# Routed experts: 24 groups of 256 token slots and 8 of 128, in turns of three and one, instead of 32 groups of 256

## The edit

There are still 32 groups and 32 loads of weights, but every fourth group has 128 slots: 7,168 slots instead of 8,192. An expert with n 128-slot halves takes n // 2 groups of 256, in order from the front; where n is odd, the last half goes to a small group, handed out from the end. Large groups that are left over may serve no one. `run_experts` takes three large groups and one small one in each turn; in the small one the matmuls up have 128 columns, the Gelus are 128 wide, and there is one pass down and not two. The first two groups of a turn, in buffers 0 and 1, are followed by the third in buffer 0 and the small one in buffer 1. The zeroing of `expert_in` has 7 transfers of 1 MB instead of 8. The chain on VectorE that works out the slots has more small steps.

```diff
 GM = 256
-NG = 2 * N // GM + NX
-NSLOT = NG * GM
+NS = NX
+NBIG = 2 * N // GM
+NG = NBIG + NS
+NSLOT = NBIG * GM + NS * P
...
+            link(dve.tensor_scalar(upto[:], cum[:, :, NT - 1], float(P - 1), None, ALU.add))
+            link(dve.tensor_copy(ngi[:, 0], upto[:]))
+            link(dve.tensor_scalar(ngi[:, 0], ngi[:, 0], P.bit_length() - 1, None, ALU.arith_shift_right))
+            link(dve.tensor_scalar(ngi[:, 1], ngi[:, 0], 1, None, ALU.arith_shift_right))
+            dve.tensor_copy(halves[:], ngi[:, 0])
+            link(dve.tensor_copy(pairs[:], ngi[:, 1]))
+            link(dve.scalar_tensor_tensor(out=odd[:], in0=pairs[:], scalar=-2.0, in1=halves[:], op0=ALU.mult, op1=ALU.add))
...
+            link(dve.tensor_tensor(late[:], pos[:], edge[:].unsqueeze(2).broadcast_to([P, NX, NT]), ALU.is_ge))
+            dve.tensor_tensor(late[:], late[:], shift[:].unsqueeze(2).broadcast_to([P, NX, NT]), ALU.mult)
...
-    gt = GM // P
+    gt = (2, 2, 2, 1)
+
+    def where(i, v):
+
+        if v < 3:
+            return i * 3 + v, (i * 3 + v) * GM, 2
+        return i + NBIG, i * P + NBIG * GM, 1
...
+            for b in range(2):
+                sp.sem_inc(stored[b], 16)
+                load(0, b)
+            with sp.Fori(0, NS - 1) as i:
+                for v in range(4):
+                    save(i, v)
+                    load(i + v // 2, (v + 2) % 4)
...
             def body(i, more):
-                for b in range(2):
-                    g = i * 2 + b
-                    pe.wait_ge(loaded[b], (i + 1) * 64)
+                for v in range(4):
+                    b, g, width = v % 2, i * 4 + v, gt[v] * P
+                    pe.wait_ge(loaded[b], (i * 2 + v // 2 + 1) * 64)
                     pe.wait_ge(kept, g + 2)
                     for f in range(fb):
 
                         pe.wait_ge(shaped, g * fb + f + 1 - before(f, 3, fb) + CREDIT)
                         for k in range(DC):
-                            last = pe.matmul(up_ps[:, f % 3, 0:GM], w1[:, b, k, f * P:(f + 1) * P], xt[:, b, k, :], start=(k == 0), stop=(k == DC - 1))
+                            last = pe.matmul(up_ps[:, f % 3, 0:width], w1[:, b, k, f * P:(f + 1) * P], xt[:, b, k, 0:width],
+                                             start=(k == 0), stop=(k == DC - 1))
                         last.then_inc(up, 1)
...
-                    for j in range(gt):
-                        pe.wait_ge(out_made[1 - b], i + 1)
+                    for j in range(gt[v]):
+                        pe.wait_ge(out_made[1 - b], i * 2 + v // 2 + 1)
...
-                        act.activation(hid[:, f, :], up_ps[:, f % 3, 0:GM], ACT.Gelu, bias=b1[:, b, f:f + 1]).then_inc(shaped, 1)
+                        act.activation(hid[:, f, 0:width], up_ps[:, f % 3, 0:width], ACT.Gelu, bias=b1[:, b, f:f + 1]).then_inc(shaped, 1)
```

More of the change, by code:

```diff
@@ L1645 @@
 GM = 256
-NG = 2 * N // GM + NX
-NSLOT = NG * GM
-assert NG % 2 == 0
+NS = NX
+NBIG = 2 * N // GM
+NG = NBIG + NS
+NSLOT = NBIG * GM + NS * P
+HALVES = NSLOT // P
+assert (2 * N + NX * (P - 1)) // P <= HALVES and GM == 2 * P and NBIG == 3 * NS and NSLOT % (8 * P) == 0
 def route_and_share(nc, c, acc, degree, xnt, x, xn, router, weights, loads, best, slots, expert, rows):
@@ L1686, in route_and_share @@
         cum = m.sb("pl_cum", [P, NX, NT])
-        ng1, ng2, cumg, base, gid = (m.sb("pl_" + n, [P, NG]) for n in ("ng1", "ng2", "cumg", "base", "gid"))
-        ngi = m.sb("pl_ngi", [P, NX], I32)
+        upto, halves, pairs, odd, cum_pairs, cum_odd, edge, base, shift, odd_gid, beyond = (
+            m.sb("pl_" + n, [P, NX]) for n in ("upto", "halves", "pairs", "odd", "cum_pairs", "cum_odd", "edge", "base", "shift",
+                                               "odd_gid", "beyond"))
+        gid, index = (m.sb("pl_" + n, [P, NG]) for n in ("gid", "index"))
+        back = m.sb("pl_back", [P, NX])
+        ngi = m.sb("pl_ngi", [P, 2, NX], I32)
         pos = m.sb("pl_pos", [P, NX, NT])
@@ L1693, in route_and_share @@
         less = m.sb("pl_less", [P, NG, NX])
+        odd_less = m.sb("pl_odd_less", [P, NX, NX])
+        late = m.sb("pl_late", [P, NX, NT])
         hid = m.sb("ff0_hid", [P, fb, chunk])
@@ L1890, in _ @@
                                         tot[:].rearrange("p e t -> p (e t)"), 0.0, ALU.mult, ALU.add))
[L1891 to L1895, removed]
@@ L1896, in _ @@
-            link(dve.tensor_tensor(base[:, 0:NX], cumg[:, 0:NX], ng2[:, 0:NX], ALU.subtract))
-            link(dve.tensor_scalar(base[:, 0:NX], base[:, 0:NX], float(GM), None, ALU.mult))
+            link(dve.tensor_scalar(upto[:], cum[:, :, NT - 1], float(P - 1), None, ALU.add))
+            link(dve.tensor_copy(ngi[:, 0], upto[:]))
+            link(dve.tensor_scalar(ngi[:, 0], ngi[:, 0], P.bit_length() - 1, None, ALU.arith_shift_right))
+            link(dve.tensor_scalar(ngi[:, 1], ngi[:, 0], 1, None, ALU.arith_shift_right))
@@ new lines, in _ @@
+            dve.tensor_copy(halves[:], ngi[:, 0])
+            link(dve.tensor_copy(pairs[:], ngi[:, 1]))
+            link(dve.scalar_tensor_tensor(out=odd[:], in0=pairs[:], scalar=-2.0, in1=halves[:], op0=ALU.mult, op1=ALU.add))
+            dve.tensor_tensor_scan(cum_pairs[:], c.ones[:, 0:NX], pairs[:], 0.0, ALU.mult, ALU.add)
+            dve.tensor_scalar(edge[:], pairs[:], float(GM), None, ALU.mult)
+            link(dve.tensor_tensor_scan(cum_odd[:], c.ones[:, 0:NX], odd[:], 0.0, ALU.mult, ALU.add))
@@ new lines, in _ @@
+            dve.tensor_tensor(base[:], cum_pairs[:], pairs[:], ALU.subtract)
+            link(dve.tensor_tensor(shift[:], odd[:], cum_odd[:], ALU.subtract))
+            dve.tensor_scalar(base[:], base[:], float(GM), None, ALU.mult)
+            link(dve.tensor_scalar(shift[:], shift[:], float(P), float((HALVES - 1) * P), ALU.mult, ALU.add))
+            link(dve.tensor_tensor(shift[:], shift[:], edge[:], ALU.subtract))
+            link(dve.tensor_tensor(shift[:], shift[:], base[:], ALU.subtract))
@@ L1899, in _ @@
             link(dve.tensor_tensor(pos[:], cum[:], tot[:], ALU.subtract))
-            link(dve.tensor_tensor(pos[:], pos[:], base[:, 0:NX].unsqueeze(2).broadcast_to([P, NX, NT]), ALU.add))
             link(dve.tensor_tensor(pos[:], pos[:], place_ps[:, 0:NT * NX].rearrange("p (t e) -> p e t", e=NX), ALU.add))
+            link(dve.tensor_tensor(late[:], pos[:], edge[:].unsqueeze(2).broadcast_to([P, NX, NT]), ALU.is_ge))
+            dve.tensor_tensor(late[:], late[:], shift[:].unsqueeze(2).broadcast_to([P, NX, NT]), ALU.mult)
@@ L1902, in _ @@
+            link(dve.tensor_tensor(pos[:], pos[:], base[:].unsqueeze(2).broadcast_to([P, NX, NT]), ALU.add))
+            link(dve.tensor_tensor(pos[:], pos[:], late[:], ALU.add))
             for n in range(2):
@@ L1909, in _ @@
             dve.tensor_copy(slots[:], row[:]).then_inc(placed, 1)
-            link(dve.tensor_tensor(less[:], cumg[:, 0:NX].unsqueeze(1).broadcast_to([P, NG, NX]),
-                                   c.iota[:, 0:NG].unsqueeze(2).broadcast_to([P, NG, NX]), ALU.is_le))
-            link(dve.tensor_reduce(gid[:], less[:], AX.X, ALU.add))
+            dve.tensor_copy(index[:, 0:NBIG], c.iota[:, 0:NBIG])
+            for j in range(0, NS, 2):
+                dve.memset(index[:, NBIG + j:NBIG + j + 2], float(NBIG + j // 2))
+            link(dve.tensor_scalar(back[:], c.iota[:, 0:NX], -1.0, float(NS - 1), ALU.mult, ALU.add))
+            link(dve.tensor_tensor(less[:], cum_pairs[:].unsqueeze(1).broadcast_to([P, NG, NX]),
+                                   index[:].unsqueeze(2).broadcast_to([P, NG, NX]), ALU.is_le))
+            dve.tensor_reduce(gid[:], less[:], AX.X, ALU.add)
+            link(dve.tensor_tensor(odd_less[:], cum_odd[:].unsqueeze(1).broadcast_to([P, NX, NX]),
+                                   back[:].unsqueeze(2).broadcast_to([P, NX, NX]), ALU.is_le))
+            link(dve.tensor_reduce(odd_gid[:], odd_less[:], AX.X, ALU.add))
+            dve.tensor_scalar(beyond[:], gid[:, NBIG:NG], float(NX), None, ALU.is_ge)
+            link(dve.tensor_tensor(odd_gid[:], odd_gid[:], gid[:, NBIG:NG], ALU.subtract))
+            link(dve.tensor_tensor(odd_gid[:], odd_gid[:], beyond[:], ALU.mult))
+            link(dve.tensor_tensor(gid[:, NBIG:NG], gid[:, NBIG:NG], odd_gid[:], ALU.add))
             dve.tensor_scalar(expert[:], gid[:], float(NX - 1), None, ALU.min)
@@ L1954, in run_experts, with load @@
         b2 = m.sb("x_b2", [P, 2, D])
-        xr = m.sb("x_xr", [P, 2, gt, D])
+        xr = m.sb("x_xr", [P, 2, 2, D])
         xt = m.sb("x_xt", [P, 2, DC, GM])
         hid = m.sb("x_hid", [P, fb, GM])
-        y = m.sb("x_y", [P, 2, gt, D])
+        y = m.sb("x_y", [P, 2, 2, D])
         turn = m.ps("x_turn", [P, DC, GM])
         up_ps = m.ps("x_up", [P, 3, 512])
-        down_ps = m.ps("x_down", [P, gt, 512])
+        down_ps = m.ps("x_down", [P, 2, 512])
         @block.sync
         def _(sp):
-            def load(b, g):
```

(79 more changed lines are left out.)

## The program it belongs to

```
shared = gelu(x @ W1s + b1s) @ W2s + b2s
rw = softmax(x @ Wr)                      # 8 experts
topw, topi = top_k(rw, 2)
topw = topw / sum(topw)
mask = sum(one_hot(topi, 8) * topw[..., None], axis=-2)
h = gelu(einsum('bsd,edf->bsef', x, W1p) + b1p)     # 256 -> 1024, per expert
priv = einsum('bsef,efd->bsed', h, W2p) + b2p       # 1024 -> 256, per expert
return shared + einsum('bsed,bse->bsd', priv, mask)
```

## The kernel as it stood

| | us |
|---|---|
| time before, median of 3 runs (3123.8 to 3129.41) | 3125.5 |
| span of the profiled execution | 3122.1 |
| TensorE matmul busy in the span | 2437.5 (78%) |
| x_up matmuls of the routed experts (L2010, 1,024 instructions) | 227.9 |
| x_down matmuls of the routed experts (L2021, 1,024 instructions) | 229.6 |
| Gelu of the routed experts on ScalarE (L2040, 256 of 128x256) | 121.1 |
| issues of W1 and W2 for the routed experts | 32 of 1,024 KB each |

### Its profile

The page is one execution under the profiler, slowest core; times in us unless marked ns, Lnnn a source line. Parts: engine busy times, 40 slices in busy tenths (PEclk is TensorE's granted clock), DMA queues, the critical chain, the costliest instruction groups (busy, mean ns, idle before and its releaser), DMA issues. The chain is left out here.

```text
span 3122.1 us, 44085 instructions
## 1 busy us (share of the span) xinstructions
PE 2437.5 (78%) x12032; PEld 1808.1 (58%) x12032; DVE 1410.9 (45%) x3370; ACT 1080.1 (35%) x2815; POOL 1372.3 (44%) x1391
## 2 busy tenths in 40 slices
PE   3899457667669989999994788887655987875996
PEld 3465234444447768888873455554554765654675
DVE  6555356666673200000006211223577665555767
ACT  2422234444432112232222444335302654442320
POOL 1122477777710230000005777777450777775300
PEclk8999777878879899999997899888855999998998
DMA  5256444444410035566544433333293333333001
GB/s 194 91 172 200 139 111 114 118 115 114 113 43 1 34 115 176 178 195 192 177 153 126 139 105 106 106 105 106 72 320 117 100 104 103 102 103 118 30 1 42
DMA packets 241516, 370.86 MB, mean 119 GB/s; under 512 B 65485, under 2 KB 171545, under 8 KB 241308
## 3 DMA queue, kind: packets, MB, share of 16 engines
q0 software_dynamic: 63632, 179.42, 19.6%
q1 hardware_dynamic: 147200, 157.34, 16.0%
q10 hardware_dynamic: 30476, 31.66, 3.0%
HBM read 306.69 MB, written 61.61 MB: 118 GB/s over the span
## 5 line engine op out<-in xcount | busy, mean ns | idle before, releaser
L1135 POOL DMA_INDIRECT ag_rows<-rows,e_bsrc x392 | 390.6, 996 | 244.5 <-SPq L1146 116.4
L1353 POOL DMA_INDIRECT at_rows<-values,e_brow x392 | 389.4, 993 | 139.8 <-issue 92.0
L2563 POOL DMA_INDIRECT cm_rows<-rows,e_bsrc x392 | 371.6, 948 | 140.0 <-issue 92.3
L1429 PE MATMUL at_part<-at_msg,x 128*128 128x265 f32 x880 | 277.7, 461 | 87.9 <-DVE at_msg L1584 51.6
L2643 PE MATMUL cm_part<-cm_rows,cm_one 128*128 x880 | 265.7, 441 | 96.7 <-SPq L2570 78.8
L1160 PE MATMUL banks<-ag_msg,ag_one 128*128 128x258 f32 x880 | 241.6, 410 | 98.5 <-DVE ag_msg L1192 54.6
L2643 PEld LDWEIGHTS cm_part<-cm_rows,cm_one 128*128 128x128 f32 x880 | 173.9, 214 | 181.0 <-issue 160.4
L2084 POOL DMA_INDIRECT je_y<-expert_out,slots x50 | 47.7, 954 | 522.5 <-POOLq L75 507.2
L1429 PEld LDWEIGHTS at_part<-at_msg,x 128*128 128x128 f32 x880 | 184.0, 225 | 158.8 <-DVE at_msg L1584 80.6
L1160 PEld LDWEIGHTS banks<-ag_msg,ag_one 128*128 128x128 f32 x880 | 167.8, 200 | 157.9 <-DVE ag_msg L1192 71.3
L2765 DVE TENSOR_TENSOR h<-h,cm_part 128x256 f32 x220 | 92.2, 419 | 360.2 <-PE cm_part L2643 330.1
(11 more groups left out here) (614 smaller groups left out, 4114.6 us busy)
## 6 DMA issues: line engine op xcount, KB each, us to landing
x_w<-in_L_ffn_W1p SPq DMA_DIRECT2D x32, 1024.0 KB
x_w<-in_L_ffn_W2p SPq DMA_DIRECT2D x32, 1024.0 KB
values<-p_hv ACTq DMA_DIRECT2D x25, 1088.0 KB, 4.9
p_brow<-local_row SPq DMA_DIRECT2D x44, 320.0 KB, 3.8
xn_acc<-local_row SPq DMA_DIRECT2D x44, 320.0 KB, 5.6
xn_acc<-low_row SPq DMA_DIRECT2D x49, 256.0 KB
expert_in<-z_z POOLq DMA_DIRECT2D x8, 1024.0 KB
x_xr<-expert_in SPq DMA_DIRECT2D x32, 256.0 KB, 2.7
```

Source lines behind the costliest of these rows:

```text
L1135: pool.indirect_dma_start(rows[:, b % slots, k, :], None, table, bass.IndirectOffsetOnAxis(index[:, k, b:b + 1], 0)).then_inc(gathered[b % ...
L1353: pool.indirect_dma_start(rows[:, b % RING, k, :], None, table, bass.IndirectOffsetOnAxis(e.block_row[:, k, b:b + 1], 0)).then_inc(gathere ...
L1429: last = pe.matmul(part[:, n % deep, 0:wide], one[:, n // U % 2, k, n % U, :], msg[:, n % 4, k, :], start=(k == 0), stop=(k == K2 - 1))
L2563: pool.indirect_dma_start(rows[:, b % SLOTS, k, :], None, table, bass.IndirectOffsetOnAxis(e.block_src[:, k, b:b + 1], 0)).then_inc(gather ...
```

## On the chip

About level: a run takes 0.27% less time than it did.

| | before | after |
|---|---|---|
| median of 10 runs, us | 3127.14 | 3118.17 |
| lowest and highest, us | 3123.8 to 3130.71 | 3113.96 to 3122.89 |
| span of the profiled execution, us | 3122.1 | 3120.3 |
| start of the stage's first x_up to start of its last, us | 455.7 | 453.9 |
| start of the last x_up to the first gather behind the stage, us | 19.5 | 12.1 |

The ratio of the times is 0.9973, 95% interval 0.9964 to 0.9982: 9 us faster, a good third of the 24 us that were forecast.

The account below looks back on a forecast made before the run. TensorE was taken to bound the expert stage; 21 us from seven turns and about 6.5 from the last small group made 27, less 3 allowed, net 24: 3125.5 - 24 = 3101.5 us, range 3088 to 3117.

Parts of the forecast that it names:

- TensorE bounds the expert stage: Expert stage: a group takes 14.64 us, 7.07 up and 7.17 down, each starting as the one before ends.
- The reload would be complete 11.6 us after the group ahead ended: Each turn's first large group: small group's period about 11.6 us, not 8, saving 3 us in seven turns, 21 us.
- The clock after the wait: Expert stage: waiting may lower the clock, as in the first group, 8.73 us up instead of 7.07 after 7.61 us idle.
- a way to the other side: Expert stage: reloads over 14.64 us and seven low-clock starts, 1.7 us each, give about 3130 us; chance of slower 0.04.
- 3 us for the clock and for VectorE together: Whole kernel: allowance of 3 us in all against the 27 us saved in the expert stage.
- The longer chain on VectorE: Before the scatter: more small VectorE steps cost perhaps 1 to 2 us; only tiles waiting for VectorE could pay.
- The scatter had slack: Before the expert stage: GpSimd's last work ended near 1130, the stage started after 1150, so the scatter has slack.
- The last small group: End of the expert stage: it waits for no load behind it and saves about 6.5 us.

Follow-up runs that it names:

- the filling: Changed kernel with 13 float32 128-column matmuls put behind the small group of each of the first seven turns: 3108.19 us, ratio 0.9941 to the kernel before.

## Review

### Why the prediction was wrong

Main cause, outright: the weights for the group behind a small one are reloaded while the small group computes, and they take longer than it does. So TensorE waits about 3.6 us in each of seven turns, and around its next start its granted clock falls to 0.50, so that the first x_up after it (the first matrix product of the next group) takes 8.8 to 10.2 us and not 7.07. That gives back 13.7 of the 15.2 us that these seven small groups save by taking 12.47 us and not 14.64. With 13 matmuls of no use put into the wait, the clock stayed at 1.00 in all seven turns, that x_up took 7.17 us each time, and the kernel was 10 us faster by the ratios, with the reload as late as before. What the change still earns, 9 us as measured, is above all its last group, which no reload follows (7.3 us).

Point by point:

- TensorE bounds the expert stage, and a small group is too short to hide a whole reload, so TensorE waits behind it: right. Its own work is about 8.9 us, and it took 12.47 us. When x_up was let go as soon as W1 and b1 had landed, the period fell to 9.09 us and the kernel's time to 3082.8 us.
- The reload would be complete 11.6 us after the group ahead ended, for a gain of 21 us in seven turns: it was 12.47 us in the mean and 13.1 us in two turns, with waits of 3.1 to 4.4 us, and the gain was 15.2 us. The figure came from one reload of the kernel before, where the DMA engines fell silent 11.2 to 11.4 us after the group's end. Over fourteen of its reloads that time was 11.2 to 13.2 us, about 12.1 in the mean, so the one taken was among the shorter ones. The longest had a thin tail, as behind the group that ended at 1515.30 us (kernel before, stretches of 1 us: length, busy time of PE, PEld, DVE, ACT, POOL, granted clock, DMA share, GB/s):

```profile
1527.00:1528.00 1.00, 1.00 (x6) 0.88 (x5) 0.11 (x1) 0.00 (x0) 0.00 (x0) 1.00 0.16 45
1528.00:1529.00 1.00, 1.00 (x6) 0.90 (x5) 0.00 (x0) 0.00 (x0) 0.00 (x0) 1.00 0.03 10
```

- The clock after the wait: this is the step that failed. The prediction saw that the stage's first group, after 7.61 us without work, took 8.73 us up and not 7.07, and it named seven such starts as a way to the other side, 1.7 us each. But its sum holds only 3 us for the clock and for VectorE together. It treated the low clock as a risk, when the wait that it forecast itself recurs in every turn. Measured: 1.7 to 1.8 us in six turns and 3.1 us in one, 13.7 us in all, and with VectorE's 4.1 us it is 17.8 us in place of 3. The kernel before showed that a short wait is enough, too: in the shared feed-forward, 32 matmuls behind a wait of 1.97 us took 8.86 us and not 7.07, at a granted clock that fell to 0.50.
- The longer chain on VectorE, perhaps 1 to 2 us, paid only by tiles that wait for VectorE: it cost 4.1 us. The scatter had slack, as forecast, and TensorE's shared feed-forward waits for tile additions that stand behind the chain on VectorE. The chain grew by 3.65 us, the wait for it from 1.97 to 5.62 us, and the block behind the wait by 0.42 us. With the 2.4 us of steps for the group numbers moved behind five additions, the wait was 3.22 us.
- The last small group, which waits for no reload, would save 6.5 us: it saved 7.3 us.

The sum with the measured terms is 15.2 + 7.3 - 13.7 - 4.1 = 4.7 us, in place of the 24 us forecast. With some 2.1 us of small differences ahead of the stage and in its first group it is 6.9 us at the first gather behind the expert stage, in the profiled executions; the medians of the runs differ by 9.

Charging each of the seven turns with the loss seen in the first group gives an estimate of 7 x 1.66 = 12 us, from rows that the prediction already had.

The Trainium skill tells of such a loop in "TensorE: Matmul & The Clock Gate", section "HAM oscillation — how this bites in real kernels": there the work of a step is shorter than the wait for the next step's data, the clock drops in the wait, and every single step starts cold. This case's trace agrees that the loss comes back with every such wait: seven of them cost 13.7 us, with a granted clock of 0.50 for some 3 us behind six of them and some 6 us behind the longest. It differs in that the small group's work, 8.9 us, is longer than the wait of 3.6 us, and the clock fell all the same.

### What to carry to other kernels

When a step is made shorter, look at what its length was hiding: with two sets of buffers as here, a step that is shorter than a whole reload makes the next one wait, unless the next step is let go on the part of the reload that it needs first. Where a wait on TensorE is forecast to recur, price it twice, the wait itself and the matmuls at 1.2 GHz behind it, and take the second price from any group of the same kernel that started after such a wait. And ask of each engine beside the critical one not only whether its long work has slack but what stands behind it in its queue: here TensorE paid in full for 3.65 us of small steps on VectorE.

### What the runs showed of the hardware that was not expected

- A wait of 3.14 us in the changed kernel was followed by a granted clock of 0.50. So was one of 1.97 us in the shared feed-forward of the kernel before, and there the clock fell when TensorE had been at work again for 1.4 us (kernel before, stretches of 1 us with the same columns; the block started at 1068.37):

```profile
1069.00:1070.00 1.00, 1.00 (x6) 0.90 (x5) 0.45 (x2) 0.00 (x0) 0.70 (x2) 0.89 0.29 119
1070.00:1071.00 1.00, 1.00 (x3) 0.75 (x3) 0.00 (x0) 0.00 (x0) 0.69 (x2) 0.50 0.11 29
```

- Other short waits cost nothing. Behind the remainders that the filling left, 0.18 to 1.57 us, and behind the one wait of 1.34 us that was left when x_up was let go on W1 and b1, x_up took 7.17 us.
- Float32 matmuls of 128 columns, each with its own weight load, ran at 3.73 us for 32 instructions, about half of the 7.07 us for 256 columns. The weight loads kept up, at 3.76 us for 32, though beside matmuls of 256 columns one shows a mean of 190 ns, which would be 6.1 us for 32.
